# Paired steps of a recurrence on tiled products, expert groups of two tiles in flight, and constant products between TensorE's own

## The diff under test

L1Attn takes its 16 steps in eight pairs. The value spread is made from the already projected values by a constant 64-row product for each row half, two to a pair; key sums are made in four strips of 32 output columns, four to two pairs; VectorE multiplies and scans 1024 columns at a time, and GpSimd makes the product with r. The order of value features is permuted in the weights to suit. L2Ffn has eight groups of two tiles (the last of one), with w1 and w3 in separate banks, two sets of expert weights, gated and hidden buffers, the results copied by VectorE, and the sorted rows loaded in two transfers. In TensorE's program, a table puts 938 products of two constants (128x128 by 128 columns) at 280 places between steps, into a bank that is free there. The strings of the order of steps are new for all engines. Some helpers, weight layouts and setup lines are left out here, as are the strings SPARE (a free bank for each step), WARM (the table) and RUNS.

```diff
+    def pe_spread(self, eng, p):
+        k, u, s = self.k, self, self.s
+        for j in (2 * p, 2 * p + 1):
+            half, at = j % 2, (2 * (j // 4) + j % 4 // 2) * 128
+            rows = slice(64 * half, 64 * half + 64)
+            mm = eng.matmul(k.psum[s][half][:], k.const("vrep", rows)[:, at:at + 128], k.b("t8", s, rows),
+                            start=True, stop=True, tile_position=(64 * half, 0))
+        mm.then_inc(u.pe.sem, u.pe.one(f"vb{p}"))
+    def pe_key_sums(self, eng, n):
+        k, u, s = self.k, self, self.s
+        for j in range(4 * n, 4 * n + 4):
+            at = 64 * (j % 2) + 32 * (j % 4 // 2)
+            mm = eng.matmul(k.psum[s][2][at:at + 32, :], k.const("ksum")[:, n * 32:(n + 1) * 32], k.wide(s, self.WORK[j // 2 % 4] + j % 2, 1),
+                            start=n == 0, stop=n == 3, tile_position=(0, at))
+        mm.then_inc(u.pe.sem, u.pe.one(f"os{n}"))
...
-        for j in range(self.PAIRS + 1):
-            if j < self.PAIRS:
-                eng.wait_ge(u.dve.sem, u.dve.at("bv" if j < 2 else f"kv{j - 2}"))
-                eng.matmul(k.psum[s][j % 2][:], k.vexp[:, j * 128:(j + 1) * 128], k.b("t15", s), start=True, stop=True)\
-                   .then_inc(u.pe.sem, u.pe.one(f"vb{j}"))
-            if j:
-                n = j - 1
+        for p in range(self.STEPS // 2):
+            eng.wait_ge(u.dve.sem, u.dve.at(f"kv{p - 1}" if p else "bv"))
+            self.pe_spread(eng, p)
+            yield
+            if p in (3, 5, 7):
+                eng.wait_ge(u.gps.sem, u.gps.at(f"rt{p - 2}"))
+                self.pe_key_sums(eng, (p - 3) // 2)
                 yield
-                eng.wait_ge(u.dve.sem, u.dve.at(f"rt{n}"))
-                eng.matmul(k.psum[s][2][:], k.const("ksum")[:, 30 - 2 * n:158 - 2 * n], k.b(f"t{4 + n % 2}", s),
-                           start=n == 0, stop=n == self.PAIRS - 1).then_inc(u.pe.sem, u.pe.one(f"os{n}"))
-            yield
+        eng.wait_ge(u.gps.sem, u.gps.at("rt7"))
+        self.pe_key_sums(eng, 3)
+        yield
...
-        for j in range(self.PAIRS):
-            w = f"t{4 + j % 2}"
-            eng.wait_ge(u.pe.sem, u.pe.at(f"vb{j}"))
-            if j >= 2:
-                eng.wait_ge(u.pe.sem, u.pe.at(f"os{j - 2}"))
-            eng.tensor_tensor(k.b(w, s), k.b("t13", s), k.psum[s][j % 2][:], ALU.mult).then_inc(u.dve.sem, u.dve.one(f"kv{j}"))
-            yield
-            eng.wait_ge(u.dve.sem, u.dve.at(f"kv{j}"))
-            eng.tensor_tensor_scan(k.b(w, s), k.b("t12", s), k.b(w, s), 0.0, ALU.mult, ALU.add)\
-               .then_inc(u.dve.sem, u.dve.one(f"scan{j}"))
-            yield
-            eng.wait_ge(u.dve.sem, u.dve.at(f"scan{j}"))
-            eng.tensor_tensor(k.b(w, s), k.b(w, s), k.b("t3", s), ALU.mult).then_inc(u.dve.sem, u.dve.one(f"rt{j}"))
-            yield
-        eng.wait_ge(u.pe.sem, u.pe.at("os15"))
-        eng.tensor_tensor(k.b("t6", s), k.b("t14", s), k.psum[s][2][:], ALU.add).then_inc(u.dve.sem, u.dve.one("o"))
+        eng.tensor_tensor(k.b("t2", s), k.b("t8", s), k.psum[s][0][:], ALU.mult).then_inc(u.dve.sem, u.dve.one("bv"))
+        yield
+        step = lambda ap: ap.rearrange("p (o b t) -> p o b t", o=2, t=T)
+        for p in range(self.STEPS // 2):
+            w = k.wide(s, self.WORK[p % 4], 2)
+            eng.wait_ge(u.pe.sem, u.pe.at(f"vb{p}"))
+            if p >= 4:
+                eng.wait_ge(u.pe.sem, u.pe.at(f"os{p // 2 - 2}"))
+            eng.tensor_tensor(step(w)[:, :, :, 1:T], early("t9").unsqueeze(1).broadcast_to([128, 2, NB, T - 1]),
+                              step(k.banks[s][:, 0:2 * G])[:, :, :, 0:T - 1], ALU.mult).then_inc(u.dve.sem, u.dve.one(f"kv{p}"))
+            yield
+            eng.wait_ge(u.dve.sem, u.dve.at(f"kv{p}"))
+            if p == 0:
+                eng.wait_ge(u.gps.sem, u.gps.at("decay"))
+            eng.tensor_tensor_scan(w, k.wide(s, 12, 2), w, 0.0, ALU.mult, ALU.add)\
+               .then_inc(u.dve.sem, u.dve.one(f"scan{p}"))
+            yield
+        eng.wait_ge(u.pe.sem, u.pe.at("os3"))
+        eng.tensor_tensor(k.b("t6", s), k.b("t2", s), k.psum[s][2][:], ALU.add).then_inc(u.dve.sem, u.dve.one("o"))
...
+    def pool_program(self, eng):
+        k, u, s = self.k, self, self.s
+        eng.wait_ge(u.act.sem, u.act.at("wd"))
+        eng.wait_ge(u.dve.sem, u.dve.at("zeros"))
+        eng.tensor_copy(k.b("t13", s), k.b("t12", s)).then_inc(u.gps.sem, u.gps.one("decay"))
+        yield
+        for p in range(self.STEPS // 2):
+            w = k.wide(s, self.WORK[p % 4], 2).rearrange("p (o n) -> p o n", o=2)
+            eng.wait_ge(u.dve.sem, u.dve.at(f"scan{p}"))
+            eng.tensor_tensor(w, w, k.b("t3", s).unsqueeze(1).broadcast_to([128, 2, G]), ALU.mult)\
+               .then_inc(u.gps.sem, u.gps.one(f"rt{p}"))
+            yield
...
-    N, GROUPS, EACH, HID, PARTS = 15, 5, 3, 384, ("w1", "w3", "w2")
+    N, GROUPS, EACH, HID, PARTS = 15, 8, 2, 384, ("w1", "w3", "w2")
...
+    def products(self, o, q):
+        return self.of_group(self.k.banks[self.s][:, 2 * o * G:2 * o * G + 768], q)
+    def gated(self, q):
+        return self.k.wide(self.s, 11, 3)[:, q % 2 * 768:(q % 2 + 1) * 768]
+    def hidden(self, q):
+        return self.k.wide(self.s, 0, 3)[:, q % 2 * 768:(q % 2 + 1) * 768]
+    def results(self, q, n=1):
+        return self.sorted()[:, q * 256:min((q + n) * 256, self.N * 128)]
+    def part(self, name, q, j, c=0, n=1):
+        at = (self.EACH * (q % 2) + j) * self.HID + c * 128
+        return self.k.expert[self.s][name][:, at:at + n * 128]
+    def part_in(self, name, q):
+        turn = self.N // 2 + 1 - q % 2
+        return self.k.expert_in[self.s][name, q % 2], 16 * (self.turn * turn + min(turn, self.EACH * (q // 2 + 1)))
+    def pe_product(self, eng, name, q, chunks):
+        k, u, s = self.k, self, self.s
+        for c in chunks:
+            for j in range(self.tiles(q)):
+                at = (2 * G if name == "w3" else 0) + (c * self.EACH + j) * 128
+                mm = eng.matmul(k.banks[s][:, at:at + 128], self.part(name, q, j, c), self.turned(self.EACH * q + j),
+                                start=True, stop=True)
+        if chunks[-1] == 2:
+            mm.then_inc(u.pe.sem, u.pe.one(f"{name}{q}"))
+    def pe_up(self, eng, q):
+        k, u, s = self.k, self, self.s
+        eng.wait_ge(u.act.sem, u.act.at(f"silu{q - 1}" if q else "xt0"))
+        if q == 0:
+            eng.wait_ge(u.dve.sem, u.dve.at("xt1"))
+        eng.wait_ge(*self.part_in("w1", q))
+        self.pe_product(eng, "w1", q, (0, 1, 2))
+    def pe_gate(self, eng, q):
+        k, u, s = self.k, self, self.s
+        if q:
             eng.wait_ge(u.dve.sem, u.dve.at(f"hid{q - 1}"))
         else:
             eng.wait_ge(u.act.sem, u.act.at("xt2"))
-            eng.wait_ge(u.dve.sem, u.dve.at("xt1"))
-        eng.wait_ge(k.expert_in[s][name], 48 * (self.group(q) + 1))
-        for j in range(self.EACH):
+        eng.wait_ge(*self.part_in("w3", q))
+        self.pe_product(eng, "w3", q, (0, 1))
+        yield
+        eng.wait_ge(u.dve.sem, u.dve.at(f"y{q - 1}" if q else "xt3"))
+        self.pe_product(eng, "w3", q, (2,))
+    def pe_down(self, eng, q):
+        k, u, s = self.k, self, self.s
+        eng.wait_ge(u.dve.sem, u.dve.at(f"hid{q}"))
+        eng.wait_ge(*self.part_in("w2", q))
+        for j in range(self.tiles(q)):
             for c in range(3):
-                mm = eng.matmul(k.psum[s][c][:, j * 128:(j + 1) * 128],
-                                k.expert[s][name][:, j * 384 + c * 128:j * 384 + (c + 1) * 128],
-                                self.turned(self.EACH * q + j), start=True, stop=True)
-        mm.then_inc(u.pe.sem, u.pe.one(f"{name}{q}"))
-    def pe_down(self, eng, q):
-        k, u, s = self.k, self, self.s
-        eng.wait_ge(u.dve.sem, u.dve.at(f"hid{q}"))
-        if q:
-            eng.wait_ge(u.act.sem, u.act.at(f"y{q - 1}"))
-        eng.wait_ge(k.expert_in[s]["w2"], 48 * (self.group(q) + 1))
-        for j in range(self.EACH):
-            for c in range(3):
-                mm = eng.matmul(k.psum[s][3][:, j * 128:(j + 1) * 128],
-                                self.hidden()[:, c * 384 + j * 128:c * 384 + (j + 1) * 128],
-                                k.expert[s]["w2"][:, j * 384 + c * 128:j * 384 + (c + 1) * 128], start=c == 0, stop=c == 2)
+                at = (c * self.EACH + j) * 128
+                mm = eng.matmul(k.psum[s][3][:, 256 + j * 128:384 + j * 128], self.hidden(q)[:, at:at + 128],
+                                self.part("w2", q, j, c), start=c == 0, stop=c == 2)
         mm.then_inc(u.pe.sem, u.pe.one(f"w2{q}"))
 
...
-            if q:
-                if q == 1:
-                    eng.wait_ge(u.pe.sem, u.pe.at("xt3"))
-                self.act_results(eng, q - 1)
-                yield
             eng.wait_ge(u.pe.sem, u.pe.at(f"w1{q}"))
-            if q:
-                eng.wait_ge(u.dve.sem, u.dve.at(f"hid{q - 1}"))
```

(106 more changed lines are left out.)

169 lines of the change are left out of this document (87 added, 82 removed).

## The program it belongs to

```python
# L1_attn: a recurrence per head (4 heads, 16 keys, 32 values)
def step(S, xs):
    r_t, k_t, v_t, w_t = xs
    o_t = jnp.einsum('bhk,bhkv->bhv', r_t, S) + jnp.sum(r_t * bonus * k_t, -1, keepdims=True) * v_t
    S = S * w_t[..., None] + k_t[..., None] * v_t[..., None, :]
    return (S, o_t)
# ... then a norm of each head, (o * gn_weight + gn_bias) * silu(g), and o @ o_w.T

# L2_ffn: two of 8 experts for each token, hidden width 352
scores = jax.nn.softmax(xf @ gate_w.T, axis=-1)
expert_weights, expert_indices = jax.lax.top_k(scores, K)
for e in range(E):
    xe = jnp.where((flat_idx == e)[:, None], x_rep, 0.0)
    h = jax.nn.silu(xe @ w1[e].T) * (xe @ w3[e].T)
    y = y + jnp.where((flat_idx == e)[:, None], h @ w2[e].T, 0.0)
```

## The kernel as it stood

| | |
|---|---|
| median of 3 runs | 2986.59 us (2984.47 to 2997.66) |
| profiled execution | 2984.2 us, span 2982.4 us |
| mean granted TensorE clock | 0.87 |
| TensorE matmul busy | 2534.8 us, 85% |
| VectorE, ScalarE, GpSimd busy | 1598.3, 1177.5, 273.3 us |
| span 240 to 260 us (one half in L1Attn) | TensorE 20.00, VectorE 16.46 us of 20 |
| span 480 to 500 us (gate and sort of L2Ffn) | TensorE 14.14 us of 20, clock 0.50 |
| GpSimd multiply of 128x512 (another layer, L1616) | 1119 ns mean |
| TensorE product of 128x128 by 128 columns (L2423) | 275 ns median |
| ScalarE table load ahead of Silu (L2516) | 1283 ns, 40 times |

### One profiled run, no edit

The page is one execution under the profiler, slowest core; times in us unless marked ns, Lnnn a source line. Parts: engine busy times, 40 slices in busy tenths (PEclk is TensorE's granted clock), DMA queues, the critical chain, the costliest instruction groups (busy, mean ns, idle before and its releaser), DMA issues.

```text
span 2982.4 us, 53789 instructions
## 1 busy us (share of the span) xinstructions
PE 2534.8 (85%) x21986; PEld 1565.8 (53%) x21986; DVE 1598.3 (54%) x3478; ACT 1177.5 (39%) x2054; POOL 273.3 (9%) x247
## 2 busy tenths in 40 slices
PE   5998887878999898788899989888789998887788
PEld 2554355555654544556566354455646554455655
DVE  3437864444545685354554747636444566755155
ACT  3353344333444434333434343344344524343332
POOL 0000111211000101121100010111110001101220
PEclk9999887779998898777999879787899998977878
DMA  5000002234000000324300000041420000002610
GB/s 215 2 1 1 4 5 80 87 96 140 11 5 1 1 5 10 106 61 124 106 14 1 1 4 1 10 125 42 141 90 10 5 1 1 1 2 78 191 53 8
DMA packets 79284, 137.00 MB, mean 46 GB/s; under 512 B 18112, under 2 KB 69440, under 8 KB 78144
## 3 DMA queue, kind: packets, MB, share of 16 engines
q1 hardware_dynamic: 74512, 120.99, 13.3%
q0 software_dynamic: 4384, 10.36, 1.1%
q10 hardware_dynamic: 144, 2.22, 0.2%
HBM read 117.41 MB, written 16.12 MB: 45 GB/s over the span
## 4 chain that ended last, share of the span: by engine, by line
PE 66%; DVE 14%; ACT 9%; issue 4%; POOL 3%; DMA 2%; SPq 0%; DVEq 0%; ACTq 0%; POOLq 0%
PE psum L2423 6%; PE psum L212 3%; PE psum L2436 3%; PE psum L218 3%; PE psum L2204 3%; PE psum L2198 3%; PE psum L507 2%; PE psum L1460 2%; PE psum L490 2%; PE psum L529 2%; PE psum L1415 2%; PE psum L480 2%; PE psum L875 2%; PE psum L540 2%; DVE tmp L2318 2%
## 5 line engine op out<-in xcount | busy, mean ns | idle before, releaser
L2423 PE MATMUL psum<-tmp,moe_weights 128*128 128x128 f32 x1440 | 201.5, 300 | 77.0 <-ACT tmp L2516 55.1
L2423 PEld LDWEIGHTS psum<-tmp,moe_weights 128*128 128x128 f32 x1440 | 186.8, 211 | 103.6 <-ACT tmp L2516 69.3
L2204 PE MATMUL psum<-tmp,consts 128*128 128x512 f32 x256 | 144.4, 647 | 32.1 <-DVE tmp L2322 32.0
L2318 DVE TENSOR_TENSOR_SCAN tmp<-tmp 128x512 f32<-128x512 f32 x128 | 156.7, 1224 | 2.9
L2528 DVE TENSOR_TENSOR tmp<-tmp,psum 128x1152 f32<-128x1152 f32 x40 | 54.1, 1353 | 189.6 <-PE psum L2423 189.6
L241 ACT ACTIVATE tmp<-psum 128x512 f32<-128x512 f32 x104 | 62.0, 597 | 227.3 <-PE psum L212 227.0
L1460 PE MATMUL psum<-vbd,tmp 128*64 128x18 f32 x2048 | 104.6, 240 | 45.5 <-ACT tmp L1521 45.4
L1460 PEld LDWEIGHTS psum<-vbd,tmp 128*64 128x64 f32 x2048 | 91.4, 174 | 95.5 <-ACT tmp L1521 76.9
L2198 PE MATMUL psum<-tmp,vexp 128*128 128x512 f32 x256 | 137.8, 625 | 2.3 <-DVE tmp L2308 2.3
L218 PE MATMUL psum<-tmp,consts 128*128 128x512 f32 x208 | 121.2, 676 | 12.0 <-ACT tmp L241 11.1
L212 PE MATMUL psum<-x,consts 128*128 128x512 f32 x176 | 113.6, 734 | 20.7 <-DVE x L399 10.5
(11 more groups left out here) (409 smaller groups left out, 5353.5 us busy)
## 6 DMA issues: line engine op xcount, KB each, us to landing
moe_weights<-expert_d SPq DMA_DIRECT2D x360, 192.0 KB, 2.7
moe_weights<-moe_d SPq DMA_DIRECT2D x4, 4120.0 KB, 13.6
tmp<-sorted SPq DMA_DIRECT2D x8, 960.0 KB, 4.9
results<-tmp SPq DMA_DIRECT2D x40, 192.0 KB, 3.0
weights<-weights_d SPq DMA_DIRECT2D x1, 2243.0 KB, 23.9
weights<-weights_d ACTq DMA_DIRECT2D x1, 2168.0 KB, 14.4
tmp<-x_t SPq DMA_DIRECT2D x8, 256.0 KB, 3.7
c<-ctx_t SPq DMA_DIRECT2D x8, 256.0 KB, 3.1
```

What stands on the lines that cost most here:

```text
L2204: eng.matmul(k.psum[s][2][:], k.const("ksum")[:, 30 - 2 * n:158 - 2 * n], k.b(f"t{4 + n % 2}", s), start=n == 0, stop=n == self.PAIRS - 1) ...
L2318: eng.tensor_tensor_scan(k.b(w, s), k.b("t12", s), k.b(w, s), 0.0, ALU.mult, ALU.add)\
L2423: mm = eng.matmul(k.psum[s][c][:, j * 128:(j + 1) * 128], k.expert[s][name][:, j * 384 + c * 128:j * 384 + (c + 1) * 128], self.turned(sel ...
```

## Forecast, written ahead of the run

The prediction took TensorE to bound the kernel where the change acts, with VectorE the second limit there. From 2986 us it took 110 (L1Attn), 50 (L2Ffn) and 50 (clock) to reach 2776 us, range 2650 to 2890.

## On the chip

Run time went down by 6.1%.

The changed kernel takes 2813.94 us (median of 4 runs, 2785.93 to 2824.18) where the kernel before, timed beside it, takes 2991.15 us: ratio 0.9393, 95% interval 0.9319 to 0.9467. The profiled execution took 2808.64 us, span 2806.8 us, with a mean granted clock of 0.936 (0.870 before).

What follows compares the result with a forecast made beforehand.

Steps and rivals of the forecast that it cites:

- The clock: TensorE, whole kernel: 938 constant products, about 258 us, go into idle time and hold the clock in part; net gain 50 us.
- L1Attn: L1Attn: tiled products cut TensorE work by some 177 us, VectorE's 88.7 us multiply goes to GpSimd; 110 us gained.
- The estimates of the tiled groups: L1Attn on TensorE: if tiles overlap, key sums shrink to about 36 us and the value spread to about 69 us.
- The forecast's price for GpSimd: L1Attn: GpSimd needs 2.2 us a pair, under the pair's scan of about 2.45 us, so should not set the pace.
- its example of overlap: TensorE in the kernel before: 1024 products of 499 ns mean occupy only 108.2 us, taken to show that tiles overlap.
- L2Ffn's term: L2Ffn: separate w1 and w3 banks end waits of 55.1 and 16.0 us; with halved sorted-row loads, 50 us gained.
- The other side of the forecast: Constant products ahead of ready work cost 200 us, GpSimd and VectorE eat L1Attn's 110 us: about 3040 us; slower, chance 0.04.

## Review

### Why the prediction was right in sum and wrong in its terms

The main cause of the measured 177 us is the constant products: the changed kernel without them took 2959.3 us, 145 us more than with them, and its granted clock was 0.826 instead of 0.936. They are 285.9 us of work on TensorE, and the kernel's own products shrink by 281.5 us, with less of the span at a low clock: of the stretches of 2 us into which the two spans divide, 448 of 1486 had a granted clock of 0.50 without the constant products and 144 of 1403 with them (893 and 1179 had 1.00). TensorE's busy time therefore stays nearly the same (2506.4 us without and 2480.7 us with them), while its idle time falls from 465.6 to 326.1 us: the constant products run while TensorE would wait. Only about 67 us of them stand in the chain of work that ended last. All this holds for the changed kernel's own order of steps; another order, made for a kernel without constant products, was not tried.

- **The clock was mis-sized.** The forecast gave the constant products 50 us net, reasoning that they fit in some 447 us of idle time, hold the clock in part of those stretches and delay some real work. The direction was right, a mean granted clock of 0.936 with them and 0.826 without; but no run shows the 50 us: the term measured 145 us, almost three times as much. The forecast took the clock of the kernel before, 0.870, as the one to be mended. But the rest of the change lowers it to 0.826, so there was more to mend. And the products paid for themselves: they took 285.9 us and the other products gave back 281.5 us, so that the 139.5 us by which idle time fell were gain.
- **L1Attn was mis-sized the other way.** The forecast had 177 us less TensorE work and 88.7 us less on VectorE, of which 110 us would reach the end. With full-size products put back alone the kernel took 2861.9 us: the tiles are worth 48 us. The estimates of the tiled groups, 36 and 69 us, came out at 40.5 and 76.0 us, so the work went, 132 us of it by these traces. But with the tiles the clock was lower, 0.936 instead of 0.951, and all other lines took 37.5 us more, and another 37 us became idle time of TensorE. VectorE lost the multiply of 88.7 us but only 38.8 us of busy time (1598.3 to 1559.5 us), among other things because its scans took 17.8 us more and it now copies the results of L2Ffn, 26.1 us. With the product with r put back on VectorE alone the kernel took 2830.3 us, 16 us more, with overlapping intervals: the move to GpSimd brought little or nothing. Scans took 2732 ns with that product on GpSimd and 2285 ns with it on VectorE. The forecast's price for GpSimd of 2.2 us a pair came near the median of its multiply (2358 ns); the mean was 2857 ns. The forecast read its example of overlap, 1024 records, as 1024 products; they are 512, and its estimates do not hang on that.
- **L2Ffn's term turned into a wait that the forecast left out.** The forecast took 50 us from giving w1 and w3 banks of their own, so that TensorE need not stand for Silu and the product after it, and from the halved load of the sorted rows. TensorE's waits on Silu and that product, 71.1 us, did go, but not because w3 was freed from Silu: with the wait of w3 on Silu put back alone the kernel took 2806.1 us, no more than without it, and only 6.4 us of waits on Silu came back. The waits on the sorted rows did not shrink (16.2 us before, 21.4 us after). And waits on the loads of expert weights rose from 11.3 to 82.7 us. The forecast did not price them at all, though the loads stood end to end on one queue already before, nine in 9.44 us. In the new order both halves are in L2Ffn at once, so that this queue serves 90 loads in 108 to 125 us, where in three of four turns it had 45 in 71 to 82 us. With 88 of the 360 loads left out the kernel took 2738.3 us, 76 us less. What regrouping alone brought or cost was not measured.
- **The other side of the forecast was real.** It named constant products that stand ahead of ready work as the strongest way to a slower kernel, at 200 us. With 920 of the 938 moved two steps later the kernel took 2995.4 us, 181 us more, and the products' part of the chain that ended last rose from about 67 to about 252 us. Put into the kernel before at the corresponding steps, 870 of them made it slower, 3050.0 us, with about 174 us of them in that chain. The table of places is worth as much as the products. The 3040 us that the forecast gave for this case does not follow from its own terms: without L1Attn's 110 us, and with 200 us lost instead of 50 us won by the constant products, they add up to 3136 us.

The parts add up: without constant products and without tiles the changed kernel took 3005.5 us, 0.4% above the kernel before. So new order, regrouped experts, steps in pairs and GpSimd together gave nothing, the tiles 46 to 48 us and the constant products 144 to 145 us. The predicted 2776 us is 38 us below the measured time. The sum of the forecast, 210 us, came near 177 us by luck: one term was too small and two were too large. Whether a table made for the waits of the kernel before would pay there was not tried, and the order of steps in the two kernels differs.

### What to carry to other kernels

Where an engine's granted clock differs with its activity, as TensorE's did here (0.826 when it was busy for 84% of the span, 0.936 at 88%, 0.951 at 90%), count its time as busy at each clock plus idle: a change that thins its work can hand part of the gain back through the clock (here 37.5 of 132 us), and filling the waits can win more than it costs (145 us). Put filler ahead of a step that waits, and measure it with the places shifted: two steps made a difference of 181 us with the same number of products. Look how much of the filler stands in the chain that ended last. When a wait in a stage is removed, price the next one behind it, here a queue of loads that already stood end to end, before any gain is booked; and when an order of steps brings two streams into the same stage at once, price what they share.

### What the runs showed of the hardware

The tiled products overlapped, but short of their number: four column strips took 40.5 us for 126.5 us of full products (3.1 times less), two row halves 76.0 for 122.4 us (1.6 times). Without constant products, at a lower clock, it was 49.3 for 129.8 us (2.6 times) and 91.8 for 127.4 us (1.4 times).

VectorE's scans were held up by GpSimd. In the changed kernel, VectorE and GpSimd rows of one passage:

```profile
252.75 2.29 DVE L2384 TENSOR_TENSOR_SCAN tmp<-tmp 128x1024 f32<-128x1024 f32 x1
...
255.12 2.35 POOL L2412 TENSOR_TENSOR tmp<-tmp 128x1024 f32<-128x1024 f32 x1 [7.09 <-DVE tmp L2384]
256.16 3.45 DVE L2384 TENSOR_TENSOR_SCAN tmp<-tmp 128x1024 f32<-128x1024 f32 x1
```

The scan alone took 2.29 us; the one that began while GpSimd still had 1.31 us to go took 3.45 us, 1.16 us more. The same holds for all 21 scans that began while just one multiply or copy of GpSimd's was running, with 0.30 to 1.60 us to go: each took that remainder and 2.13 to 2.16 us. With the product with r on VectorE all 64 scans took 2.27 to 2.29 us. So each of the 21 ended when an undisturbed scan would have, had it begun at the end of GpSimd's instruction, to within 0.16 us.

The records of the constant products took 272 to 583 ns each in the changed kernel, and their mean does not follow the kernel's mean clock alone: 295 ns at 0.936, 325 ns two steps later at 0.895, but 297 ns in the kernel before at 0.906.
